# A fused macaron block on one core: router logits taken from raw rows, scatters issued singly, an earlier weight reload, and part of a split on GpSimd

### Which function is being tuned?

```python
x = x + 0.5 * ffn(layernorm(x), gate_w, gate_up_proj, down_proj)
x = x + attn(layernorm(x), w_qkv, w_out)          # 16 heads of 16, causal
x = x + 0.5 * ffn(layernorm(x), gate_w, gate_up_proj, down_proj)

# ffn(x): 16 experts, 2 per token
p = sigmoid(x @ gate_w.T); p = p / p.sum(-1)
w, idx = top_k(p, 2);      w = w / w.sum(-1)
y[e] = (silu(x @ gate[e]) * (x @ up[e])) @ down[e]
out = sum over the 2 chosen experts of w * y[e]
```

### Which lines change?

- The logits of the second router come from the raw rows: the rows of x are transposed as they are, the gate weights have their mean over the features taken out once at the start (gw_centred), and ScalarE multiplies the logits by the inverse root on their way out of PSUM. The step XN, two activations per batch that wait for GpSimd's root, is gone. XT and LOGIT stand later in TensorE's list.
- The last batch's logits are computed in the second feed-forward's preamble, and its rows are made between expert tiles.
- The scatters are issued one at a time, 10 steps per batch, where there were 5 steps of two; the routing steps on VectorE are 12 per batch where there were 13, and the routing of the second class is cut in two pieces at the last batch.
- The down-projection weights are reloaded from batch 14's step on, instead of at the fifth expert tile; the second class's tables move out of their way.
- The results lie in the order (row, choice), so that one row's two results are adjacent, and are loaded through six places instead of four.
- GpSimd, and not VectorE, makes the low part of queries and keys of batches 11 to 14.

```diff
-    LATE = 4
+    LATE = 6
...
+        gwT_centred = xn[:, 1, 0:HC * E].rearrange("p (c e) -> p c e", e=E)
+        gw_mean = vsum[0:E, 0:1]
...
-        late = shared[:, 20 * H:28 * H].rearrange("p (r k h) -> p r k h", r=LATE, k=TOPK)
+        late = shared[:, 20 * H:32 * H].rearrange("p (r k h) -> p r k h", r=LATE, k=TOPK)
...
-        PE_TURN = [(-1, SCORE, 3), (-2, PASSED, 0), (-2, T, 5), (-2, T, 6), (-1, SCORE, 4), (-2, PV, 0), (-1, SCORE, 5), (-3, XT, 0), (-2, T, 7),
-                   (-2, COUNT, 1), (-2, T, 8), (-1, SCORE, 6), (-2, T, 9), (-1, SCORE, 7), (-2, PV, 1), (-3, LOGIT, 0), (-2, T, 10), (-2, T, 11),
-                   (-1, SCORE, 8), (0, COUNT, 0), (-1, SCORE, 9), (-2, PV, 2), (0, V, 0), (-2, PV, 3), (-1, SCORE, 10), (1, NORM, 0),
-                   (-1, SCORE, 11), (-2, UN, 0), (-2, UN, 1), (1, Q, 0), (-1, MAX, 0), (-2, TR, 0), (1, K, 0),
+        PE_TURN = [(-1, SCORE, 3), (-2, PASSED, 0), (-2, T, 5), (-2, T, 6), (-1, SCORE, 4), (-2, PV, 0), (-1, SCORE, 5), (0, COUNT, 0),
+                   (-2, T, 7), (-2, COUNT, 1), (-2, T, 8), (-3, XT, 0), (-1, SCORE, 6), (-2, T, 9), (-1, SCORE, 7), (-2, PV, 1),
+                   (-2, T, 10), (-2, T, 11), (-1, SCORE, 8), (-3, LOGIT, 0), (-1, SCORE, 9), (-2, PV, 2), (0, V, 0), (-2, PV, 3),
+                   (-1, SCORE, 10), (1, NORM, 0), (-1, SCORE, 11), (-2, UN, 0), (-2, UN, 1), (1, Q, 0), (-1, MAX, 0), (-2, TR, 0), (1, K, 0),
...
-        ACT_TURN = [(12, MID_Q, 0), (12, HI_K, 0), (10, ROW_L, 0), (10, T, 0), (10, T, 1), (9, XN, 0), (10, T, 2), (10, T, 3), (10, ROW_L, 1), (10, T, 4),
-                    (10, T, 5), (10, T, 6), (9, XC, 0), (10, PV, 0), (10, T, 7), (10, T, 8), (10, ROW_L, 2), (10, PV, 1), (9, LC, 0), (10, T, 9), (10, T, 10),
-                    (10, T, 11), (10, PV, 2), (12, CC, 0), (12, MID_K, 0), (10, PV, 3), (9, SIG, 0), (12, V, 0), (13, NORM, 0), (10, ROW_L, 3), (11, MAX, 0),
-                    (13, HI_Q, 0), (10, TR, 0), (10, TR, 1), (10, ROW_L, 4)]
+        ACT_TURN = [(12, MID_Q, 0), (12, HI_K, 0), (10, ROW_L, 0), (10, T, 0), (10, T, 1), (10, T, 2), (10, T, 3), (10, ROW_L, 1), (10, T, 4),
+                    (10, T, 5), (10, T, 6), (10, PV, 0), (10, T, 7), (12, CC, 0), (10, T, 8), (10, ROW_L, 2), (10, PV, 1), (10, T, 9),
+                    (9, XC, 0), (10, T, 10), (10, T, 11), (10, PV, 2), (9, LC, 0), (12, MID_K, 0), (10, PV, 3), (12, V, 0), (13, NORM, 0),
+                    (9, SIG, 0), (10, ROW_L, 3), (11, MAX, 0), (13, HI_Q, 0), (10, TR, 0), (10, TR, 1), (10, ROW_L, 4)]
...
-        POOL_TURN = [(8, FETCH, 2), (4, SCATTER, 0), (3, MASK, 10), (3, MASK, 11), (8, FETCH, 3), (4, SCATTER, 1), (7, ROOT, 0), (3, ROOT_L, 0), (9, FETCH, 0),
-                     (4, SCATTER, 2), (4, MASK, 1), (4, MASK, 2), (4, SCATTER, 3), (4, MASK, 4), (4, MASK, 5), (9, FETCH, 1), (4, SCATTER, 4),
-                     (4, MASK, 7), (4, MASK, 8)]
+        POOL_TURN = [(8, FETCH, 2), (3, MASK, 10), (4, SCATTER, 0), (3, MASK, 11), (4, SCATTER, 1), (5, LOW_K, 0), (8, FETCH, 3), (7, ROOT, 0), (9, FETCH, 0),
+                     (4, SCATTER, 2), (4, MASK, 1), (3, ROOT_L, 0), (4, MASK, 2), (6, LOW_Q, 0), (4, SCATTER, 3), (4, SCATTER, 4), (4, MASK, 4), (4, SCATTER, 5),
+                     (4, MASK, 5), (9, FETCH, 1), (4, SCATTER, 6), (4, SCATTER, 7), (4, MASK, 7), (4, SCATTER, 8), (4, MASK, 8), (4, SCATTER, 9)]
...
-        def scatter(t, signal):
+        def scatter(t, k, signal):
 
             a = sum(t >= c for c in CUT[1:-1])
             target = grouped[0:(NE_T - (0, SURE_0, SURE_1)[a]) * P, :]
-            for k in range(TOPK):
-                nc.gpsimd.indirect_dma_start(target, bass.IndirectOffsetOnAxis(slot[:, t, k:k + 1], 0), row_places[t][:, k, :], None)\
-                    .then_inc(signal, 16)
+            nc.gpsimd.indirect_dma_start(target, bass.IndirectOffsetOnAxis(slot[:, t, k:k + 1], 0), row_places[t][:, k, :], None)\
+                .then_inc(signal, 16)
 
         def scatter_first(pool):
 
-            t = scattered_first[0]
+            t, k = scattered_first[0] // TOPK, scattered_first[0] % TOPK
             if t >= CUT[1]:
                 return
             scattered_first[0] += 1
-            if t == 0:
-                pool.wait_ge(const_step, 7 + CLASSES)
-                pool.wait_ge(l["slots_ready"], 1)
-            pool.wait_ge(l["row_ready"], t + 1)
-            write_ids(t)
-            pool.wait_ge(l["ids_ready"], t + 1)
-            scatter(t, at[f"gathered{t % RING}"])
+            if k == 0:
+                if t == 0:
+                    pool.wait_ge(const_step, 7 + CLASSES)
+                    pool.wait_ge(l["slots_ready"], 1)
+                pool.wait_ge(l["row_ready"], t + 1)
+                write_ids(t)
+                pool.wait_ge(l["ids_ready"], t + 1)
+            scatter(t, k, at[f"gathered{t % RING}"])
...
+        LOW_ON_POOL = range(CUT[1] // 2 + 3, CUT[2] // 2 + 1)
...
-                nc.gpsimd.iota(ids[:, cut:cut + wide, :], [[P, wide], [wide * P, TOPK]], base=first_id, channel_multiplier=1).then_inc(const_step, 1)
+                nc.gpsimd.iota(ids[:, cut:cut + wide, :], [[TOPK * P, wide], [1, TOPK]], base=first_id, channel_multiplier=TOPK).then_inc(const_step, 1)
...
+                if kind in (LOW_Q, LOW_K) and b in LOW_ON_POOL:
+                    x = OF[kind]
+                    pool.wait_ge(at["mid_ready"], 2 * b + x + 1)
+                    nc.gpsimd.tensor_tensor(parts[:, x, 2, :], left[:, x, :], parts[:, x, 1, :], ALU.subtract).then_inc(at["low_ready"], 1)
                 if kind == ROOT_L and b < B - 1:
                     root_l(pool, b)
+                    if 2 * b + 2 == CUT[2]:
+                        pool.wait_ge(at["scoreT_done"], 3 * G * (B - 2))
+                        segments(1)
+                        segment_starts(pool, 1)
...
+                    if b == B - 2:
+                        sp.wait_ge(l["slots_ready"], 1)
+                        for g in range(0, E, 4):
+                            sp.dma_start(wd_sb[:, g:g + 4, :], down[g:g + 4].rearrange("e i h -> i e h")).then_inc(wd_loaded, 16)
...
+        def batch_logits(pe, b):
+            pe.wait_ge(l["xnT_ready"], b + 1)
+            for u in range(2):
+                for c in range(HC):
+                    last = nc.tensor.matmul(bankA[:, u * E:(u + 1) * E], xnT_l[:, c * S + u * P:c * S + (u + 1) * P], gwT_centred[:, c, :],
+                                            start=(c == 0), stop=(c == HC - 1))
+            last.then_inc(l["logits_done"], 1)
...
-                    after(pe, l["xn_ready"], 2 * b + 2)
+                    after(pe, at["x_done"], 2 * b + 2)
                     after(pe, at["left_ready"], 2 * min(b + 4, B))
+                    if b == COUNTED - 3:
+                        pe.wait_ge(l["counts_ready"], 1)
                     for u in range(2):
                         for c in range(HC):
                             last = nc.tensor.transpose(bankA[:, c * S + u * P:c * S + (u + 1) * P],
-                                                       xn[:, u, c * P:(c + 1) * P], ident[:, :])
+                                                       x_sb[:, 2 * b + u, c * P:(c + 1) * P], ident[:, :])
                     last.then_inc(l["xn_transposed"], 1)
...
-        ROWS_AT = {(B - 1, 0): 1, (B - 1, 1): 3, (B - 1, 2): 3, (B - 1, 3): 6, (B - 1, 4): 1}
+        ROWS_AT = {(B - 1, 0): 1, (B - 1, 1): 1, (B - 1, 2): 5, (B - 1, 3): 4, (B - 1, 4): 4}
...
+        def rows_transposed(act, b):
+            act.wait_ge(l["xn_transposed"], b + 1)
+            after(act, l["logits_done"], b)
+            nc.scalar.copy(xnT_l, bankA[:, :]).then_inc(l["xnT_ready"], 1)
+        def logits_out(act, b):
+            act.wait_ge(l["root_ready"], b + 1)
+            act.wait_ge(l["logits_done"], b + 1)
+            for u in range(2):
+                t = 2 * b + u
+                last = nc.scalar.activation(prob[:, t, :], bankA[:, u * E:(u + 1) * E], ACT.Identity, scale=rstd[:, t:t + 1])
+            last.then_inc(l["logits_ready"], 1)
...
-                if kind == XN:
-                    after(act, l["root_ready"], b + 1)
-                    after(act, l["xn_transposed"], b)
-                    for u in range(2):
-                        t = 2 * b + u
-                        nc.scalar.activation(xn[:, u, :], x_sb[:, t, :], ACT.Identity, scale=rstd[:, t:t + 1], bias=offset[:, t:t + 1])\
-                            .then_inc(l["xn_ready"], 1)
-                elif kind == XC:
-                    after(act, l["xn_transposed"], b + 1)
-                    after(act, l["logits_done"], b)
-                    nc.scalar.copy(xnT_l, bankA[:, :]).then_inc(l["xnT_ready"], 1)
+                if kind == XC:
+                    if b < B - 1:
+                        rows_transposed(act, b)
                 elif kind == LC:
-                    after(act, l["logits_done"], b + 1)
```

(130 more changed lines are left out.)

### What did one profiled run look like?

How to read it: one execution, slowest core, us unless ns; L and a number is a source line. 1 busy time by engine, 2 the same in 40 slices (tenths; PEclk the granted TensorE clock), 3 DMA queues, 4 the chain that set the end, 5 groups by cost and what they waited for, 6 DMA issues and landing times.

```text
span 828.3 us, 17392 instructions
## 1 busy us (share of the span) xinstructions
PE 676.5 (82%) x5417; PEld 540.7 (65%) x5434; DVE 525.2 (63%) x1602; ACT 444.6 (54%) x1030; POOL 408.5 (49%) x541
## 2 busy tenths in 40 slices
PE   2738999998698898888988799887776569999970
PEld 1428999976466676666766576665554359999960
DVE  7888644445686676567676597775445635444686
ACT  1534667664155555555555545564557556766640
POOL 4124565773443335433354224323765677777750
PEclk9859999999899999899999999999887559999995
DMA  7783555676643342324333243323411555666998
GB/s 254 260 274 103 157 173 173 187 168 128 181 129 89 102 111 85 85 79 111 110 85 88 71 110 85 91 63 89 123 48 48 176 170 178 202 192 192 300 310 266
DMA packets 101016, 121.04 MB, mean 146 GB/s; under 512 B 12352, under 2 KB 91472, under 8 KB 100944
## 3 DMA queue, kind: packets, MB, share of 16 engines
q1 hardware_dynamic: 87088, 81.82, 32.9%
q0 software_dynamic: 13824, 38.29, 16.1%
q10 hardware_dynamic: 32, 0.02, 0.0%
HBM read 51.99 MB, written 38.34 MB: 109 GB/s over the span
## 4 chain that ended last, share of the span: by engine, by line
PE 61%; DVE 17%; ACT 6%; POOL 5%; issue 5%; DMA 4%; SPq 1%; another core or an unknown queue 0%; DVEq 0%; ACTq 0%; POOLq 0%
PE bank L1193 9%; PE bank L1500 7%; PE bank L665 6%; PE bank L606 6%; PE bank L1205 4%; DVE mx L1008 4%; PE bank L685 4%; PE bank L626 4%; PE bank L1507 3%; PE bank L651 3%; PE bank L613 3%; DVE stats L1677 3%; PE bank L1183 2%; PE bank L1491 2%; ACT pr L788 2%
## 5 line engine op out<-in xcount | busy, mean ns | idle before, releaser
L1008 DVE TENSOR_REDUCE mx<-bank 128x2 f32<-128x512 f32 (+1 forms) x192 | 128.4, 686 | 87.3 <-PE bank L629 81.9
L788 ACT ACTIVATE pr<-bank 128x512 f32<-128x512 f32 x192 | 104.3, 600 | 36.5 <-PE bank L665 21.5
L1340 POOL DMA_INDIRECT spare<-normed,source x80 | 76.6, 958 | 74.0 <-PE bank L1491 41.1
L513 POOL TENSOR_SCALAR_AFFINE_SELECT pr<-pr 128x512 f32<-128x512 f32 x128 | 81.5, 662 | 48.7 <-ACT pr L788 48.2
L1193 PE MATMUL bank<-xeT,shared 128*128 128x128 f32 x640 | 86.6, 279 | 6.5 <-ACT xeT L1246 6.5
L1160 POOL DMA_INDIRECT returned<-shared,source x80 | 77.8, 972 | 27.3 <-issue 16.5
L447 POOL TENSOR_TENSOR rstd<-var,minus_half 128x2 f32<-128x2 f32 x16 | 11.3, 704 | 153.0 <-DVE var L1039 153.0
L1500 PE MATMUL bank<-xeT,shared 128*128 128x128 f32 x640 | 85.5, 277 | 0.1
L1193 PEld LDWEIGHTS bank<-xeT,shared 128*128 128x128 f32 x640 | 79.8, 196 | 7.0 <-ACT shared L1240 6.9
L1500 PEld LDWEIGHTS bank<-xeT,shared 128*128 128x128 f32 x640 | 78.7, 193 | 0.6 <-issue 0.5
L665 PE MATMUL bank<-pr,v_sb 128*32 128x256 f32 (+1 forms) x1024 | 64.6, 378 | 12.2 <-POOL pr L513 12.0
(11 more groups left out here) (340 smaller groups left out, 1543.4 us busy)
## 6 DMA issues: line engine op xcount, KB each, us to landing
shared<-parts SPq DMA_DIRECT2D x154, 128.0 KB, 2.5
grouped<-pr SPq DMA_DIRECT2D x80, 132.0 KB
spare<-grouped SPq DMA_DIRECT2D x80, 132.0 KB, 2.4
spare<-parts SPq DMA_DIRECT2D x70, 128.0 KB, 2.7
shared<-returned SPq DMA_DIRECT2D x32, 256.0 KB
normed<-shared SPq DMA_DIRECT2D x8, 512.0 KB, 3.3
wgu_sb<-_L_ffn_gate_up_proj_dram SPq DMA_DIRECT2D x8, 512.0 KB, 9.0
wd_sb<-in_L_ffn_down_proj_dram SPq DMA_DIRECT2D x8, 512.0 KB, 8.5
```

The costliest lines, as they stand in the source:

```text
L513: nc.gpsimd.affine_select(out=m, in_=m, compare_op=ALU.is_ge, fill=0.0, base=0, pattern=[[0, 4], [1, P]], channel_multiplier=-1).then_inc( ...
L788: nc.scalar.activation(dst.rearrange("p h n -> p (h n)"), bank[n % 3][:, :], ACT.Exp).then_inc(at["exp_ready"], 1)
L1008: nc.vector.tensor_reduce(mx[:, u, h0:h0 + nh], bank[3 + n % 2][:, :].rearrange("p (h k) -> p h k", h=nh), AX.X, ALU.max).then_inc(at["max ...
L1340: nc.gpsimd.indirect_dma_start(xe[r], None, normed, bass.IndirectOffsetOnAxis(source[:, j:j + 1], 0)).then_inc(xe_loaded[r], 16)
```

### What were the times without the change?

| | before |
|---|---|
| time, median of 3 runs (lowest, highest) | 826.67 us (824.93, 831.37) |
| the profiled execution | 830.03 us, span 828.3 us |
| busy: PE, DVE, ACT, POOL | 676.5, 525.2, 444.6, 408.5 us |
| chain that ended last | PE 61%, DVE 17%, ACT 6%, POOL 5%, issue 5%, DMA 4% |
| 310 to 360 us (attention): PE, DVE, ACT, POOL busy | 44.72, 33.02, 25.19, 21.17 us of 50 |
| 640 to 660 us (last batch): PE, DVE, ACT, POOL busy | 13.99, 13.94, 12.29, 13.30 us of 20 |
| 740 to 828 us: PE busy, mean DMA share, moved | 61.96 us, 0.80, 257 GB/s |

### What happened to the run time?

Change in run time: -4.5%.

The changed kernel takes 791.42 us (788.42 to 794.37) where the kernel before, run beside it, takes 827.91 us (824.93 to 831.37). The ratio is 0.9554, 95% interval 0.9528 to 0.958: 4.5% faster, or 36.5 us between the medians. The prediction was 790 us, range 774 to 808.

What follows compares the result with a forecast made beforehand. TensorE sets the pace in attention, pausing each batch for exponentials behind GpSimd's root. From 826.7 us: minus 25 (pause), 3 (scatters), 5 (last batch), 4 (tail), plus 1 (centring), about 790 us, range 774 to 808.

Steps and rivals of the forecast that it cites:

- The step that failed: Attention: ScalarE waits in order for GpSimd's root at the router's normalising, exponentials queue behind; removing that step frees 25 us.
- Attention: Per batch 1.7 of 2.3 us kept, over 15 batches 25 us, plus about 3 us from waits for masks.
- the pause: TensorE's largest idle piece, once per batch: transposed scores wait for exponentials, 36.9 us in 16 times; 25 us to gain.
- Paired scatters and masks: Attention: TensorE waited 12.0 us for GpSimd's masks, mostly behind paired scatters; single ones give back about 3 us.
- The last batch: VectorE routes until shortly before TensorE resumes; routing cut in two and last logits out of the way give about 5 us.
- The tail: Behind the last expert tile blending waits for loads; two more places and adjacent results save about 4 us.
- The start: At the kernel's start, the centring costs about 1 us.
- GpSimd's low parts: Four batches of attention: two 0.6 us steps per batch leave VectorE, not TensorE; worth zero within 2 us.
- The way to the other side: Attention: low parts and later steps delay masks, keys, projections while the clock falls: about 832 us; slower by over 1%: 0.03.

Runs made afterwards that it cites:

- raw rows alone: The kernel before with only the logits from raw rows, centred gate weights and no step XN, lists otherwise in the old order: 813.01 us against 830.82 us, ratio 0.9822.
- root early on GpSimd: The changed kernel with one entry of GpSimd's list moved back, the root ahead of the gather and first mask: 822.97 us against 828.81 us, ratio 0.9925.

### Why was the prediction right, and where its reasons were not?

The time was right (790 us said, 791.4 us measured), and so was the place: a pause of TensorE in every batch of attention, in which exponentials or masks stand behind the inverse root that GpSimd takes for the router. That the sum came within 2 us is luck in part: one term was missing and others were too large. The main cause of the measured outcome is that neither ScalarE's exponentials nor GpSimd's first mask of the next batch stand behind this root any more. Putting one entry of GpSimd's list back, the root ahead of the gather and the first mask, took the changed kernel from 791.4 to 823.0 us (ratio to the kernel before 0.9925 instead of 0.9554).

- **The step that failed: where the wait sits.** The prediction said that ScalarE, working in order, stood at its normalising of rows until the root was there, and that taking this step out frees the exponentials. That is half of it. With the step taken out alone, the kernel before went from 830.8 to 813.0 us only, and TensorE waited for masks as long as it had waited for exponentials: 19.7 us in 8 times from 255 to 461 us, both times. Behind ScalarE's wait a second one was hidden, on GpSimd: root, gather (1.02 us) and then the masks, in one list. And the root itself came late because GpSimd stood idle for VectorE's moments of the finished batch, 153.0 us in 16 times before; in a batch with the root early it was 9.7 us, in one of the changed kernel 0.17 us. The prediction has no term for the root's new place in GpSimd's list, behind the next batch's first mask; it is what lets the masks through. A wait put back on ScalarE beside the early root cost nothing more that the runs resolve (823.1 against 823.0 us), and the two activations that had stood there, put back as work alone, cost nothing either (792.3 us).
- **Attention, 28 us predicted (25 for the pause, 3 for the masks), 32.4 us measured.** The prediction had 1.7 of the 2.3 us of pause per batch gained. In a batch of the traces only 1.3 us of idle time went, because waits of 0.58 us for masks and 0.59 us for ScalarE's copy came in; but 1.26 us of busy time went too, for which the prediction had no term: the same 202 multiplications took 21.62 us at a granted clock of 1.00 (all of it at TensorE's higher level) where they had taken 22.88 us at 0.93. Over the 15 batches TensorE's busy time fell from 340.1 to 320.3 us and its idle time from 53.5 to 40.9 us. So of the 28 us of idle time that were predicted 12.6 came, and that 19.8 us of busy time, a term the prediction lacked, made up for the rest is luck.
- **Paired scatters and masks, 3 us predicted: nothing.** The waits for masks grew from 12.0 to 22.1 us, and with the scatters in pairs again the kernel took 791.8 us. In the last batches the chain of the changed kernel goes back and forth between masks and scatters, and whether they are cut in ones or twos made no difference.
- **The last batch, 5 us predicted: 8.0 us, and 4.6 us given back.** From the last copy of maxima to the first expert tile it went from 46.7 to 38.7 us; the raw rows alone had it at 43.9 us. But the expert tiles then took 132.3 instead of 127.7 us. GpSimd's list has all row scatters of the later classes ahead of the first return of results, and there are 16 places for results. The first down multiplication came 39.1 us earlier (639.8 instead of 678.9 us), the first return only 31.4 us earlier (668.86 instead of 700.30 us): VectorE waited for it for 5.2 us, having no free place, and TensorE had a gap of 3.6 us. This is read from the trace; no run took it apart.
- **The tail, 4 us predicted: 4.7 us**, 26.2 to 21.5 us behind the last down multiplication, with the DMA moving 327 GB/s instead of 268 there. The changed kernel with the root put back early, which keeps the six places and the adjacent results, had 20.7 us there, and the kernel before with the raw rows alone, which has neither, 27.4 us. The two were not separated.
- **The start, 1 us predicted: not shown.** The changed kernel took 1.6 us more there than the kernel before (235.7 against 234.1 us). But kernels with the same start as the changed one took from 233.7 us (with the root put back early) to 237.5 us (with the low parts on VectorE again), so single executions spread by more than the term.
- **GpSimd's low parts, zero within 2 us: not refuted.** Made by VectorE again, the kernel took 794.4 us (787.5 to 796.4), which the runs can't tell from 791.4; they don't show a zero within 2 us either.
- **The way to the other side** came true in small: the later transposes brought a new wait of 10.3 us in 15 times for ScalarE's copy, and there is one of 3.3 us at batch 14, where the maxima's small transfer, issued behind four loads of 512 KB of weights, took 5.86 us in the chain. With the raw rows alone, where these weights are loaded later, TensorE waited for no such transfer for more than 0.9 us; that the loads held it up is read from this and not tried by itself. Neither was near the size of the pause, and the clock, which this way said would fall, rose.

GpSimd's root in the kernel before (busy, mean ns of one, idle time of GpSimd before it and what ended it):

```profile
L447 POOL TENSOR_TENSOR rstd<-var,minus_half 128x2 f32<-128x2 f32 x16 | 11.3, 704 | 153.0 <-DVE var L1039 153.0
```

The chain of the changed kernel shows the small transfer at batch 14 and, at the last batch, the end of the row scatters with the first return behind it (start, duration, what):

```profile
566.44 5.86 DMA spare<-nmaxT
...
666.34 0.96 POOL grouped L460
667.60 0.96 POOL grouped L460
668.86 2.44 DMA returned<-shared,source
672.17 0.69 PE bank L1239 x2
```

VectorE's wait for that return, 660 to 676 us of the changed kernel (total, times, longest):

```profile
DVE shared L1319 <- DMA returned<-shared,source: 7.3, 3, 5.2
```

Left open: no run tried the root's later place with the normalising of rows still in ScalarE's list, or the raw rows and this place without the rest of the change. So it is shown that the later place is needed for the gain, and not that it and the raw rows are enough. It was not tried either what earlier moments on VectorE would give. Nor is it known why the kernel with the raw rows alone kept the granted clock at 1.00 in its batches of 23.9 us, with a pause of 2.40 us, where 2.46 us go with 0.93 before. This has a price: with the root put back early the changed kernel is 10 us slower (823.0 us) than the kernel with the raw rows alone (813.0 us), though the pauses are as long, so the parts of the change do not add up.

### What carries over to other kernels?

When several engines that work in order wait for one small result, the trace of TensorE names only the wait that ends last; take it away and the next list shows the same wait under another name, here 19.7 us for exponentials and then 19.7 us for masks. Before taking out such a step, look in every engine's list for what stands behind the same result, ask what the result itself waits for (here VectorE's moments), and move the result behind the work that TensorE needs. And price a recurring pause of TensorE by the whole batch, busy time included: here half of what a batch gained, 1.26 of 2.56 us, was faster multiplications.

### What did the runs show of the hardware?

Neither the length of a pause nor the order of the lists settles the granted clock by itself. These are the pauses at exponentials or masks from 255 to 461 us, and how many of them went with a stretch of multiplications at the lower of TensorE's two levels, 1.2 GHz instead of 2.4:

| kernel | pauses | with the lower level |
|---|---|---|
| before | 8 of 2.46 or 2.47 us | 8 |
| raw rows alone | 7 of 2.40 us, 1 of 2.88 us | 1 |
| root early on GpSimd | 7 of 2.39 us, 1 of 2.88 us | 4 |
| after | 9 of 0.58 us | 0 |

With the root early three successive batches of the same work were granted 0.94, 0.88 and 1.00 and took 26.30, 27.46 and 24.69 us. The low stretch begins around the end of the pause: in the kernel before once 1.7 us behind it (at 394.0 us, the pause ended at 392.28 us), elsewhere already within it. The chain of the kernel with the root early shows the second of the three batches, where the low level holds from the pause on: L685 is a group of 16 multiplications that comes right behind the wait and again later, L599 a group of 4 between them.

```profile
391.90 1.51 PE bank L685 x16
...
395.01 0.85 PE bank L599 x4
...
397.57 0.94 PE bank L685 x16
```

One batch further on, behind a wait of 2.39 us, the first group took 0.86 us and the group of 4 took 0.44 us. The Trainium skill, in "TensorE: Matmul & The Clock Gate", section "HAM oscillation — how this bites in real kernels", tells of a loop in which TensorE waits for DMA for about 3 to 5 us in every step and every step then starts at the lower clock. The traces agree in part: with a shorter wait of 2.46 us the kernel before shows the lower clock in eight batches of eight, but with 2.40 us the kernel with the raw rows alone shows it in one of eight.

A gather or scatter kept GpSimd itself for about 1 us before the next mask began (a gather took 1.02 us in the chain, and scatters in a row followed each other every 1.27 us), so in its list each held up what followed as long as one and a half masks (0.65 us each).
